# Gate chunks, gated sums and output products at other tiles of a scan stage

### Which function is being tuned?

```python
proj = jnp.einsum('blh,eh->ble', hidden_states, in_proj_w)
h, gate = jnp.split(proj, 2, axis=-1)
...
dA = jnp.exp(dt[..., None] * A)
dBu = (dt * h)[..., None] * Bp[:, :, None, :]
def step(s, xs):
    dA_t, dBu_t = xs
    s = s * dA_t + dBu_t
    return (s, s)
_, states = jax.lax.scan(step, s0, ...)
y = jnp.einsum('lben,bln->ble', states, Cp)
y = y + h * D
y = y * jax.nn.silu(gate)
return jnp.einsum('ble,he->blh', y, out_proj_w)
```

### Which lines change?

The eight gate chunks have one list of tiles, six of them below 64; `gate_out` stands two tiles behind the product in place of the same tile. The transposes of the second half's input lie between the third and the fourth chunk. The gated sums' transposes, the output products, the additions to x and the columns of the later modulation (`COLUMNS`) have other tile numbers. `skip_term` has no separate clearing product; its first product starts the bank.

```diff
-EARLY_GATE = 20, 24, 28, 32
-LATE_U = 40, 44, 48, 52
-LATE_GATE = 66, 70, 74, 78
-EARLY_Y = 83, 86, 89, 92
-EARLY_OUT = 95, 96, 103, 104
-X_TILES = 100, 108
-COLUMNS = 110
+GATE_TILES = 20, 25, 30, 50, 55, 60, 66, 71
+LATE_U = 34, 38, 42, 46
+GATES_BEFORE_U = 3
+EARLY_Y = 82, 85, 88, 91
+EARLY_OUT = 94, 96, 100, 102
+X_TILES = 98, 104
+COLUMNS = 106
...
-                clear(c)
...
-                    mm(ps[:, c, j * P:(j + 1) * P], hc[:, j, tokens], skip[:, j, :], start=False, stop=False)
+                    mm(ps[:, c, j * P:(j + 1) * P], hc[:, j, tokens], skip[:, j, :], start=j == 0, stop=False)
...
-                if i in EARLY_GATE:
-                    c = EARLY_GATE.index(i)
-                    if c:
-                        pe.wait_ge(s["gate_out"], c)
-                    else:
+                if i in GATE_TILES:
+                    c = GATE_TILES.index(i)
+                    if c == 0:
                         pe.wait_ge(s["ld_wing"], 16)
                         pe.wait_ge(s["gate_raw"], 1)
+                    elif c == GATES_BEFORE_U:
+                        pe.wait_ge(s["uT_sb"], 2 * EC)
+                    else:
+                        pe.wait_ge(s["gate_out"], c)
                     gate_proj(c, 7)
...
-                        pe.wait_ge(s["gate_out"], HC)
+                        pe.wait_ge(s["gate_out"], GATES_BEFORE_U)
                     u_transpose(u_late[j], 7)
-                if i in LATE_GATE:
...
-                    gate_proj(HC + c, 7)
...
-                if i - 1 in EARLY_GATE:
-                    gate_tanh(EARLY_GATE.index(i - 1))
-                if i - 1 in LATE_GATE:
-                    gate_tanh(HC + LATE_GATE.index(i - 1))
+                if i - 1 in GATE_TILES:
+                    gate_tanh(GATE_TILES.index(i - 1))
...
-                if i in EARLY_GATE:
-                    gate_out(EARLY_GATE.index(i))
-                if i in LATE_GATE:
-                    gate_out(HC + LATE_GATE.index(i))
+                if i - 2 in GATE_TILES:
+                    gate_out(GATE_TILES.index(i - 2))
```

### What did one profiled run look like?

One profiled execution on the slowest core, in us unless ns is written; L12 is line 12 of the kernel. 1 busy time (PEld: TensorE's weight loads), 2 busy tenths in 40 slices (PEclk: granted clock), 3 DMA queues, 4 the chain that ended last, 5 costly groups with the idle time before them and its releaser, 6 DMA issues.

```text
span 385.8 us, 5812 instructions; the slowest of 8 cores (372.0 to 385.8 us)
## 1 busy us (share of the span) xinstructions
PE 348.9 (90%) x2203; PEld 275.8 (71%) x2203; DVE 270.7 (70%) x437; ACT 238.7 (62%) x393; POOL 183.7 (48%) x99
## 2 busy tenths in 40 slices
PE   4899799999999999998999989988887969989785
PEld 1645447998789998766988889977765633758674
DVE  0586514878788999888798999973379657552765
ACT  2673536689889999975799989714326451132421
POOL 1150100299988999779999889920000002000033
PEclk9688768888888888887999999999999996799999
DMA  6910000521113343370163112000999100000000
GB/s 142 310 58 3 0 0 1 107 61 29 54 29 55 55 49 56 46 212 27 29 136 63 48 55 56 0 2 11 265 340 332 59 0 0 1 2 0 2 2 14
DMA packets 10971, 26.11 MB, mean 68 GB/s; under 512 B 2592, under 2 KB 3232, under 8 KB 10176
## 3 DMA queue, kind: packets, MB, share of 16 engines
q1 hardware_dynamic: 10656, 25.72, 26.4%
q10 hardware_dynamic: 288, 0.03, 0.1%
HBM read 25.55 MB, written 0.20 MB: 67 GB/s over the span
## 4 chain that ended last, share of the span: by engine, by line
PE 66%; DVE 13%; ACT 12%; issue 4%; DMA 2%; POOL 1%; SPq 0%; POOLq 0%; DVEq 0%; ACTq 0%
PE ps L700 12%; PE ps L724 10%; PE ps L588 4%; PE ps L581 4%; PE ps L739 3%; PE ps L892 3%; ACT sw L1260 3%; ACT dA_ring L1249 3%; DVE st_ring L1713 3%; PE ps L627 3%; DMA wcol<-in_wcol_dram 2%; PE ps L714 2%; PE ps L540 2%; PE ps L1030 2%; PE ps L985 2%
## 5 line engine op out<-in xcount | busy, mean ns | idle before, releaser
L1513 POOL TENSOR_TENSOR st_ring<-st_ring,cbc 128x2048 f32<-128x2048 f32 x31 | 141.3, 4561 | 14.2 <-DVE st_ring L1713 9.1
L1260 ACT ACTIVATE sw<-uT,bct 128x512 f32<-128x512 f32 x120 | 85.3, 711 | 19.8 <-PE ps L700 16.6
L1249 ACT ACTIVATE dA_ring<-dt_,aneg 128x512 f32<-128x512 f32 x128 | 90.2, 709 | 0.0
L700 PE MATMUL ps<-ident,sw 128*128 128x128 f32 x480 | 80.2, 295 | 2.8 <-DVE st_ring L1713 1.2
L724 PE MATMUL ps<-ident,st_ring 128*128 128x128 f32 x512 | 80.9, 290 | 0.2 <-POOL st_ring L1513 0.2
L1713 DVE TENSOR_TENSOR_SCAN st_ring<-dA_ring,carry,ps 128x512 f32<-128x512 f32 x64 | 77.6, 1267 | 3.6 <-ACT dA_ring L1249 2.1
L1713 DVE TENSOR_TENSOR_SCAN st_ring<-dA_ring,ps 128x512 f32<-128x512 f32 x64 | 74.1, 1204 | 6.6 <-PE ps L700 3.0
L724 PEld LDWEIGHTS ps<-ident,st_ring 128*128 128x128 f32 x512 | 65.4, 151 | 6.5 <-issue 5.4
L700 PEld LDWEIGHTS ps<-ident,sw 128*128 128x128 f32 x480 | 60.9, 151 | 6.9 <-ACT sw L1260 3.2
L1560 POOL TENSOR_TENSOR g<-hT,g 128x512 f16<-128x512 f32 (+2 forms) x7 | 7.4, 1053 | 49.0 <-DVE g L2044 49.0
L1551 POOL TENSOR_TENSOR ks<-kk,wkt 128x512 f32<-128x512 f32 x2 | 2.6, 1322 | 54.7 <-ACT wkt L1389 54.7
(11 more groups left out here) (324 smaller groups left out, 528.5 us busy)
## 6 DMA issues: line engine op xcount, KB each, us to landing
cbc<-c_rows SPq DMA_DIRECT2D x32, 256.0 KB, 4.2
w<-in_w_dram SPq DMA_DIRECT2D x3, 1600.0 KB, 22.0
x<-in_x_dram SPq DMA_DIRECT2D x2, 512.0 KB, 9.3
wmix<-in_win_dram SPq DMA_DIRECT2D x2, 512.0 KB, 11.4
wg<-in_wg_dram SPq DMA_DIRECT2D x1, 1024.0 KB, 9.0
wu<-in_wu_dram SPq DMA_DIRECT2D x1, 1024.0 KB, 11.7
wd<-in_wd_dram SPq DMA_DIRECT2D x1, 1024.0 KB, 14.8
dt_<-in_wcol_dram SPq DMA_DIRECT2D x1, 768.0 KB, 8.1
```

The lines of the kernel that those rows point to most:

```text
L700: last = nc.tensor.transpose(dst, sw[:, k % 2, c, j * P:(j + 1) * P], ident[:])
L1249: A(dA_ring[:, i % (2 * EC), :], dt_[:, j, half(th)], ACT.Exp, scale=aneg[:, n, j:j + 1])\
L1260: ins = A(sw[:, k % 2, c, :], uT[:, th * HC + c, :], ACT.Copy, scale=bct[:, th * HC + c, n:n + 1])
L1513: tt(states, states, over(cbc[:, k % RING, :].unsqueeze(1), [P, EC, HT]), ALU.mult).then_inc(s["cmul_done"], 1)
```

### How fast was the old version?

| what | value |
|---|---|
| time, median of 3 runs | 376.92 us (375.61 to 384.93) |
| profiled execution, span of the slowest core | 385.8 us (core 5) |
| profiled execution, spans of the 8 cores | 372.0 to 385.8 us |
| longest of the three times, beside that span | 384.93 us |
| busy share: PE, DVE, ACT, POOL | 90%, 70%, 62%, 48% |

### What was predicted before the run?

It took the scan stage to have little spare on any engine, with VectorE's scans setting the end. Terms 2.05 + 5.9 + 1 - 3.6 summed to 5.4 us of gain, giving 371.5 us, range 367 to 377.5.

### What happened to the run time?

The kernel now needs 1.5% less time.

The changed kernel took 371.87 us in the median of 4 runs (371.18 to 372.0), beside 377.77 us (375.61 to 384.93) for the kernel before on the same chip. The ratio is 0.985, with a 95% interval of 0.982 to 0.989: faster by 1.5%, so within 2%. There the stage repeats to about 0.2 us from core to core unless said otherwise. The 384.93 us run stands apart from the three others of the kernel before; their median is 376.92 us, and beside it the gain is 5.05 us.

What follows compares the result with a forecast made beforehand.

Steps and rivals of the forecast that it cites:

- The forecast for this stretch: Window 144 to 174 us: two chunks leave, 1.4 us of VectorE work and some 4.5 us idle back, 5.9 us.
- The later read: Gate read on VectorE, two tiles later, finds the tanh done; 7.9 us of wait over eight reads is the ceiling.
- the output products and x updates at earlier tiles: Output products and x updates in the scan stage, moved to earlier tiles: counted as nothing.
- the chunk that leaves the first window: Window around the first four gate chunks, TensorE full: one chunk leaves and gives back 2.05 us.
- The three chunks at tiles 50, 55 and 60: Window 120 to 144 us: three chunks bring TensorE to 27.6 us there, 3.6 us longer.
- The clearing products: Eight clears go, 0.38 us of TensorE each, 3 us, of which 1 us counted on the path.
- The way to no gain: Scan stage: TensorE starves the scans, three chunks cost 6.15 us, half-time idle becomes waiting for sums; about 381 us.

### Why the prediction came close, and where it missed

The forecast was 371.5 us and the measured median 371.87 us, but the two are near each other for reasons that are only in part the forecast ones. It put 5.4 us of gain into the scan stage; the scans gave 2.8 us (174.4 to 171.6). The rest of the gain lies outside the scans, and that it filled the total up to near the forecast is luck.

**The main cause** is the move of the four later gate chunks: two of them left the stretch of tiles 64 to 84, where the sums of the first half are multiplied by the gate and leave their banks, and the other two stand five tiles apart there in place of four. Before, VectorE waited there for each of four tanh (ScalarE's step of a gate chunk), 1.04, 1.07, 1.07 and 2.68 us, and TensorE dropped to its lower clock for 3.4 us. That stretch went from 34.8 to 28.4 us: VectorE stood 5.0 us less there and had 1.4 us less to do. Moving those four chunks alone, to tiles 56, 61, 66 and 71 of the kernel before, took it to 28.9 us and the scans from 174.4 to 171.0 us, with the read, the clears and all other tiles as they were. Whether the number of chunks or the distance between them does it was not separated. The forecast for this stretch was 5.9 us back: 1.4 us of VectorE's work, as two chunks leave, and 4.5 us of its idle time. That was near the 6.4 us measured, but the removed wait that was to give back the idle time was not needed for it: with the change in place and the read put back to its tile the stretch took 29.0 us, and with the later read alone, the chunks where they were, it took 36.3 us, and 34.6 us on the two cores whose clock did not fall there.

**The later read was mis-argued.** The prediction took it to remove a wait of up to 7.9 us, less what VectorE would lose to another engine, and its sum has no term for such a loss. Alone it made the scans 2.5 us longer (176.9 us): the wait moved to TensorE, which stood 5.6 us for bank 7, the PSUM bank that every chunk passes through, because a read two tiles later also returns the bank two tiles later, and the next chunk was four tiles behind. With the new spacing, mostly five tiles, it is worth 2.3 us: put back to the same tile, the scans took 173.9 us.

**The step that failed in the sum** is "the output products and x updates at earlier tiles I count as nothing". At the tiles of before, with the rest of the change in place, the scans took 170.4 us: those tile numbers cost 1.2 us. The second failed term is the chunk that leaves the first window, counted at 2.05 us: tiles 20 to 36 gave 0.5 us. TensorE had been full there, but ScalarE was nearly so too (20.85 of 21 us from 87 to 108 us before, 20.82 after), and that was on the profile to be read. The 0.5 us needed the later read as well: with the read put back these tiles took 23.5 us, 0.8 more than before, although the chunk was gone from them.

**Terms that held better.** The three chunks at tiles 50, 55 and 60 were forecast to cost 3.6 us, because TensorE would be overfull; tiles 36 to 64 rose by 3.0 us. The size was near, the reason is not shown: TensorE was busy 33.4 of 36.5 us there after the change. VectorE, busy without a gap there before (33.5 us), got 1.8 us more to do and stood 1.2 us. The clearing products were counted at 1 us and are worth 0.6 us (the scans took 172.2 us with them put back), in tiles 0 to 20. The Trainium skill, "PSUM — Partial Sum Buffer", section "The four PSUM rules", says why a first product can do a clear's work: the one that starts a group clears the written-bits over the whole bank, so later products onto the other columns overwrite. The trace shows the price of the eight separate products, no more than that.

**What was won at half time was not all kept.** Moving the chunks alone won 5.9 us in tiles 64 to 84, paid 1.9 us in tiles 36 to 64, where VectorE and ScalarE had been busy all the time, and 0.6 us behind tile 84. There TensorE met GpSimd: it waited 0.2 us for it before, 2.5 us with the chunks alone moved and 2.8 us with the whole change. Time won before it need not reach the end: with the last chunk at tile 78 in place of 71 tiles 64 to 84 took 0.8 us longer, and the scans ended no later.

**The rest of the time.** From the start of the last scan to the end the code is the same, and took 135.7 to 140.2 us before on the six cores that are read (0 to 3, 6 and 7), 13.7 to 21.9 us of it at the lower clock, and 136.1 to 136.3 us after, 10.2 us of it at the lower clock, on all eight. The mean of the six is 137.8 us, 1.7 more than after, and another 0.5 us lies ahead of the first scan, which came 59.5 to 62.0 us after a core's first instruction before (60.9 in the mean of the six) and 58.4 to 62.2 us after (60.4 in the mean of the eight). Together that is 2.2 us, about what lies between the 5.05 us that the whole kernel gained, with the run of 384.93 us left aside, and the scans' 2.8 us; but these are means over the cores of one execution each, set beside medians of the slowest core. The kernels of the experiments, with the same code there, took 135.1 to 139.4 us on comparable cores. So this part moves with where the clock falls in a run, and no run shows that the change caused it.

**The way to no gain did not come.** It had TensorE starve the scans and VectorE's idle time at half time turn into a wait for the sums; after the change VectorE was busy 29.00 of 30 us from 144 to 174 us.

### What carries over to other kernels?

When a buffer passes through three engines, a later read saves its own wait and delays the buffer's return. Change the read and the spacing of the uses together, or the wait may turn up at the writer: here 2.5 us were lost with a spacing of four tiles and 2.3 us won with the spacing of the change. Look for side work that stands where other dependent steps meet, as the gate chunks did at half time, and look up the price of moving it on every engine of the window it goes to, not only on the one that seems to bind. When a forecast total comes out right, still cut the gain by stretches: here 2.8 of 5.05 us lay where the change acted.

### What did the runs show of the hardware?

A stretch of 3.4 us at TensorE's lower clock cost the scan stage 1.6 to 1.7 us each time that otherwise equal cores could be compared: 176.9 us beside 175.2 us (later read alone), 172.6 beside 171.0 us (chunks moved alone), and in the kernel before 176.0 us on the core that had two such stretches beside 174.4 us on those with one. The Trainium skill, "TensorE: Matmul & The Clock Gate", Part 1, names two states that one will see, 1.2 and 2.4 GHz; the trace agrees for these stretches, with 1,057 ns for a chunk's longest product in one and a median of 592 ns over all. By this price about 1.7 of the 6.4 us won at half time may be the clock; that is an estimate, as no core ran the kernel before without that stretch. With the later read alone tiles 64 to 84 took 36.3 us with such a stretch in them and 34.6 us without.

The gate read on VectorE took 687 ns (median of eight) when it stood right behind the tanh that ScalarE makes of the same bank, and 661 ns two tiles later; with the read put back into the tile of its product in the changed kernel it was 688 ns again, and 662 ns with the later read alone in the kernel before. Why is not shown. Each of the slower reads also came just after VectorE had stood, and scans that came after a wait were longer by about as much: in the second half of the kernel before 1,280 ns (median of the five that followed over 0.2 us of idle time) beside 1,258 ns (median of the 55 without a gap).
